# Graph network of four layers: basis coefficients made in the second layer's edge pass instead of the update stage

## The chip, the cores and the metric

One core of a Trainium2 chip runs the whole program in one launch. The metric is the device time in microseconds; the median of three runs stands in the table below.

## The reference

Four graph layers run one after the other on the same 6250 nodes of 128 features and the same 100,000 edges, each on a normalised input and with its result added to its input. The change touches what two of them need:

```
# second layer (attention), scores from tanh(x)
score = neighs @ high_atts - 0.5 * (neighs @ diff_atts)
m = segment_max(score, rows); e = exp(score - m[rows]); att = e / segment_sum(e)[rows]
out = segment_sum(neighs * att)
# third layer (relations in bases)
a = w_comp[etypes]            # 100,000 edges x 8 bases, 64 relations
msg = sum over b of a[:, b] * (x[src] @ weight[b]);  msg = msg * norm
out = segment_sum(msg, dst) + h_bias + x @ loop_weight
```

The basis coefficients are `a * norm`: eight numbers for each edge, from its relation and its weight. They depend on no layer's result, only on the inputs, and are read first in the third layer's edge pass.

## The kernel before

The program is a row of stages, each with its own buffers and semaphores. At a stage's end all engines meet at a barrier, SP clears the stage's semaphores, and all go on. Each engine works through its own instructions in the order in which the code lists them; nothing reorders them between engines but the semaphores that they wait for. The stages that matter here:

- `middle`, the update stage of the first layer (a gated update of all nodes, two normalisations, then the second layer's table of node rows). It begins with the basis coefficients. ScalarE puts the relation of each edge into `rel`, TensorE turns it, and SP stores it to memory as `rel_rows`. Then 49 steps (`STEPS`) of 16 tiles follow: ScalarE's queue loads eight rows of `rel_rows` to each half of the partitions (L1371), VectorE compares them with the relation's number, which gives flags (`relation_hots`, L1445), TensorE multiplies the flags with three pieces of `w_comp` (L1278, eight matmuls), VectorE adds up the pieces out of the accumulators (L1451) and multiplies with the edges' weights (L1454), and SP stores the result to `coef` (L1252). The update proper starts behind that on VectorE and TensorE. GpSimd has its own work in this stage: `scatter_by_source` (L224) writes 312 columns (`BEFORE_COUNTS`) of the edge list, sorted by source, to memory.
- `build_adjacency`, which counts edges by matmuls. GpSimd does the other 470 columns of the scatter in it.
- `edges1`, the edge pass of the second layer. Its 832 tiles of edges are taken in 208 groups of four. GpSimd gathers the four tiles' node rows (L217) into a ring of eight groups (`R1`), and takes a place of the ring again when TensorE has made its sums. The other engines run `for_groups`: a loop whose turn holds eight groups, one step for each, with stages at fixed lags. In step k ScalarE makes the scores of group k (L1604), the exponentials of k-1 (L1611), scales the sums of k-3 (a small exponential, L1616, then four copies, L1622) and copies the weights of k-2 (L1630). VectorE accumulates the four sums of group k-4 into the nodes' windows (L1701), and between these makes the maxima of k-1 (L1661), the masks of k+1 (L1653), the deviations of k-1 (L1668) and the running maxima and ratios of k-2 (L1678 to L1688). Ahead of each step's accumulations VectorE's queue loads five window numbers from memory on the chip into registers (`load_windows_of`, L1010). TensorE turns the scores (L1722) and weights (L1729) and makes the products (L1737). SP has one transfer in the pass.

In the rows below, `edge`, `mid` and `acc` are names of several stages' buffers with the numbers left out.

Of the kernel before, what the change touches and what calls it, by code (L numbers as in the profile page):

```python
# [6 lines left out]
BF16 = mybir.dt.bfloat16  # L7
F16 = mybir.dt.float16
I32 = mybir.dt.int32
# [400 lines left out]
def prologue(nc, A, D, K, region):  # L410

    with Scope(nc, "pro") as s:
# [72 lines left out]
        of_row = s.sb("of_row", [P, 3, HOT], I32)  # L485
# [676 lines left out]
def middle(nc, A, D, K, region):  # L1162
# [8 lines left out]
    with Scope(nc, "mid") as s:  # L1171
        comp, rest = s.sb("comp", [P, BASES]), s.sb("rest", [P, BASES])
        piece, pieces = s.sb("piece", [P, BASES, 3], BF16), s.sb("pieces", [P, 2, BASES * 3], BF16)
        rel = s.sb("rel", [P, DT], BF16)
        coef = s.sb("coef", [P, 2, 2, BATCH_TILES // 2, BASES])
        half_of, rel_number = s.sb("half_of", [P, 1]), s.sb("rel_number", [P, 1])
# [22 lines left out]
        relrow = [t[:, :].bitcast(BF16) for t in (z_, arg, new, out)]  # L1199
        relhot = [before_gru[:, first:first + 4 * P].bitcast(BF16) for first in (4 * TILES, 4 * TILES + 4 * P, 0)]  # L1200
# [11 lines left out]
        p_c, mixed = p_g[:, :, 0:BATCH_TILES * BASES * 3], [p_b[:, z * P:(z + 1) * P] for z in range(2)]  # L1212
        rel_turned = p_t[:, :, :].rearrange("p z c -> p (z c)")
        q = {n: s.sem(n) for n in ("comp_in", "split", "rel_staged", "rel_turned", "rel_copied", "rel_out", "relhot_done", "coef_sum", "mixed", "coef_done",
# [3 lines left out]
        coef_out = [s.sem(f"coef_out{z}") for z in range(2)]  # L1218
        relrow_in = [s.sem(f"relrow_in{z}") for z in range(4)]
# [12 lines left out]
        def _(sp):  # L1232
# [21 lines left out]
            for z in range(2):  # L1254
                sp.wait_ge(coef_out[z], 16 * len(range(z, STEPS, 2)))
# [11 lines left out]
        def _(pe):  # L1267
# [5 lines left out]
            pe.wait_ge(q["split"], 2)  # L1273
            for n in range(STEPS):
                pe.wait_ge(q["relhot_done"], n + 1)
                wait(pe, q["mixed"], n - 3)
                for j in range(BATCH_TILES // 2):
                    m = pe.matmul(p_c[:, n % 4, j * 6 * BASES:(j + 1) * 6 * BASES], relhot[n % 3][:, j * P:(j + 1) * P],  # L1278
                                  pieces[:, :, :].rearrange("r h c -> r (h c)"), start=True, stop=True)
                m.then_inc(q["coef_sum"], 1)  # L1280

            pe.wait_ge(q["loaded"], 16 * LOADS)
            pe.wait_ge(q["coef_done"], STEPS)

# [76 lines left out]
        def _(act):  # L1361
# [4 lines left out]
            act.wait_ge(q["rel_out"], 32)  # L1366
            for n in range(STEPS):
                wait(act, q["relhot_done"], n - 3)
                for half in range(2):
                    first = n * BATCH_TILES + half * (BATCH_TILES // 2)  # L1370
                    act.dma_start(relrow[n % 4][half * RELS:(half + 1) * RELS, :],  # L1371
                                  D["rel_rows"][first:first + BATCH_TILES // 2, :].rearrange("(a t) s -> a (t s)", a=1).to_broadcast(
                                      [RELS, BATCH_TILES // 2 * P])).then_inc(relrow_in[n % 4], 16)

# [52 lines left out]
        def _(v):  # L1427
# [14 lines left out]
            def relation_hots(n):  # L1442
                v.wait_ge(relrow_in[n % 4], 32 * (n // 4 + 1))
                wait(v, q["coef_sum"], n - 2)
                v.tensor_scalar(relhot[n % 3], relrow[n % 4], rel_number[:, 0:1], None, ALU.is_equal).then_inc(q["relhot_done"], 1)  # L1445

            def coefficients(n):
                z = n % 2
                v.wait_ge(q["coef_sum"], n + 1)
# [1253 lines left out]
```

## Time and profile before

| | us |
|---|---|
| median of 3 runs (6746.28 to 6768.46) | 6760.3 |
| the profiled execution | 6760.43 |
| its span on the core | 6758.6 |

| stretch, us | what runs |
|---|---|
| 2122 to 2136 | update stage: relations staged and stored |
| 2136 to 2219 | update stage: basis coefficients |
| 2219 to 2582 | update stage: the update, normalisations, table |
| 2582 to 3256 | adjacency |
| 3256 to 4348 | second layer's edge pass |

Over the whole span TensorE is busy 72%, VectorE 70%, GpSimd 61% and ScalarE 39%. These shares are means over stages with different limits. What a change in one stage is worth is read from that stage: from which engine reaches the barrier last, and from what each engine waits for ahead of its instructions.

### The profile page before, as it was taken

Reading aid. Unit: us, or ns where it says so; the run is one execution under the profiler, and the core shown is the slowest. Engines: PE = TensorE matmul, PEld = TensorE weight load, DVE = VectorE, ACT = ScalarE, POOL = GpSimd, SP = SyncE. Lnnn points to the kernel's source line nnn. Section 1 sums busy time; section 2 is a strip of 40 time slices with the busy share of each in tenths; the row PEclk is TensorE's granted clock in tenths of the full one; section 3 lists DMA queues with packets and bytes.
Section 4 is the critical chain, followed back from the end, with each engine's and each line's share of the span. In section 5 each row is a group of like instructions: output and inputs, shape, how many; then the busy total and the mean of one; then the engine's idle time right before and its main releaser. Section 6 shows DMA issues by size and latency. Waiting matters only on the chain. (4 is left out here: it accounts for less than half of the span.)

```text
span 6758.6 us, 123704 instructions
## 1 busy us (share of the span) xinstructions
PE 4895.5 (72%) x28255; PEld 3582.7 (53%) x28255; DVE 4709.0 (70%) x14456; ACT 2668.4 (39%) x6109; POOL 4114.7 (61%) x4116
## 2 busy tenths in 40 slices
PE   7676865778996745777566655556777777799999
PEld 4334644678885421322355545434444446688878
DVE  9997795556666368998666666677788885544343
ACT  0000011344452121477677767501234552454544
POOL 7777776777776775776577777467777761101010
PEclk9886787999997877999776777689999998899999
DMA  1001233222223001122222222333334445576777
GB/s 52 3 3 33 78 97 85 55 55 54 55 55 103 24 20 42 57 89 95 70 53 53 53 53 54 41 94 93 105 119 132 141 139 190 189 278 236 266 262 248
DMA packets 341186, 663.15 MB, mean 98 GB/s; under 512 B 113029, under 2 KB 228345, under 8 KB 340218
## 3 DMA queue, kind: packets, MB, share of 16 engines
q1 hardware_dynamic: 132590, 345.14, 15.1%
q0 software_dynamic: 140160, 189.73, 12.7%
q10 hardware_dynamic: 67852, 121.43, 5.0%
q8 instruction: 252, 4.13, 0.3%
q14 instruction: 332, 2.72, 0.1%
HBM read 502.69 MB, written 153.29 MB: 97 GB/s over the span
## 5 line engine op out<-in xcount | busy, mean ns | idle before, releaser
L1935 POOL DMA_INDIRECT edge_rows<-tab,all_slots x784 | 892.3, 1138 | 359.4 <-issue 235.5
L217 POOL DMA_INDIRECT edge_rows<-tab,edge_slots x832 | 806.7, 970 | 325.0 <-issue 253.2
L224 POOL DMA_INDIRECT slots_s<-source_pays,source_row_s x782 | 761.8, 974 | 329.7 <-issue 247.2
L614 POOL DMA_INDIRECT slots_d<-all_slots,pro_row_d x782 | 760.2, 972 | 268.5 <-issue 247.2
L1994 PE MATMUL edge_cells<-edge_hot,edge_own 128*128 128x256 f32 x1960 | 655.0, 417 | 364.0 <-DVE edge_own L1975 333.6
L1073 POOL DMA_INDIRECT all_x<-tab_src,all_slots x784 | 744.4, 949 | 254.5 <-issue 238.6
L2579 PE MATMUL conv_p_o<-conv_cast,conv_high 128*128 128x512 f32 (+1 forms) x1911 | 729.9, 386 | 17.4 <-ACT conv_cast L2442 9.9
L2579 PE MATMUL conv_p_o<-conv_cast,conv_low 128*128 128x512 f32 (+1 forms) x1911 | 723.9, 383 | 0.0
L2321 PE MATMUL adj_cells<-adj_hot_joint,adj_hot_low 128*128 128x448 bf16 x1960 | 491.5, 360 | 307.8 <-DVE adj_hot_joint L2304 197.4
L1994 PEld LDWEIGHTS edge_cells<-edge_hot,edge_own 128*128 128x128 f32 x1960 | 303.1, 195 | 559.6 <-issue 516.0
L1962 DVE SCALAR_TENSOR_TENSOR edge_hot<-edge_numbers,all_slots,edge_coef 128x256 f32 x980 | 467.2, 477 | 177.8 <-issue 160.8
L1737 PE MATMUL edge_p_u<-edge_rows,edge_prob 128*128 128x129 f32 x1664 | 341.3, 368 | 329.8 <-ACT edge_prob L1630 329.8
L1097 DVE SCALAR_TENSOR_TENSOR acc_acc<-acc_acc,pair_keep,edge_p_a 128x130 f32 x980 | 342.8, 350 | 325.1 <-DVE acc_acc L1097 164.7
L2304 DVE TENSOR_SCALAR adj_hot_joint<-adj_numbers,adj_joint,adj_offset 128x896 bf16<-128x896 f16 x980 | 524.9, 536 | 0.3 <-issue 0.2
L1701 DVE SCALAR_TENSOR_TENSOR acc_acc<-acc_acc,edge_ratio,edge_scaled 128x129 f32 x832 | 289.8, 348 | 336.2 <-ACT edge_scaled L1622 334.6
L2321 PEld LDWEIGHTS adj_cells<-adj_hot_joint,adj_hot_low 128*128 128x128 bf16 x1960 | 188.7, 96 | 610.7 <-issue 552.1
L1737 PEld LDWEIGHTS edge_p_u<-edge_rows,edge_prob 128*128 128x128 f32 x1664 | 287.8, 260 | 396.7 <-ACT edge_prob L1630 351.1
L2416 POOL MEMSET all_h<- 128x6272 f32 x3 | 16.1, 5364 | 760.9 <-ACT conv_high L2467 760.9
L1123 PE MATMUL edge_p_h<-all_x,all_ident 128*128 x1960 | 392.7, 282 | 114.6 <-ACT all_x L1144 114.4
L1998 PE MATMUL edge_blocks<-all_h,edge_own 128*128 128x448 bf16 (+1 forms) x1960 | 450.2, 312 | 0.0
L1967 DVE TENSOR_SCALAR all_h<-all_h 128x672 bf16<-128x672 f16 x980 | 448.5, 458 | 0.0
L2579 PEld LDWEIGHTS conv_p_o<-conv_cast,conv_high 128*128 128x128 f32 x1911 | 362.1, 189 | 86.4 <-DVE conv_low L2500 10.1
(492 smaller groups left out, 11700.2 us busy)
## 6 DMA issues: line engine op xcount, KB each, us to landing
all_slots<-adjacency SPq DMA_DIRECT2D x126, 896.0 KB, 4.7
conv_ring<-adjacency SPq DMA_DIRECT2D x126, 896.0 KB, 4.7
adjacency<-adj_counts ACTq DMA_DIRECT2D x49, 896.0 KB
adjacency<-edge_counts ACTq DMA_DIRECT2D x49, 672.0 KB
sums<-edge_sums ACTq DMA_DIRECT2D x49, 512.0 KB
fin_sums<-sums SPq DMA_DIRECT2D x49, 512.0 KB, 4.6
edge_rows<-tab,edge_slots POOLq DMA_INDIRECT x832, 2.5
tab_src<-all_x SPq DMA_DIRECT2D x50, 260.0 KB
```

The lines of the kernel that those rows point to most:

```text
L217: pool.indirect_dma_start(out=rows[:, slot, j, :], out_offset=None, in_=table[:, :], in_offset=bass.IndirectOffsetOnAxis(ap=index, axis=0) ...
L224: pool.indirect_dma_start(out=D["slots_s"][:, :], out_offset=bass.IndirectOffsetOnAxis(ap=K["row_s"][:, c:c + 1], axis=0), in_=K["pays"][: ...
L614: pool.indirect_dma_start(out=D["slots_d"][:, :], out_offset=bass.IndirectOffsetOnAxis(ap=row_d[:, c:c + 1], axis=0), in_=payd[:, c, :], i ...
L1073: pool.indirect_dma_start(out=rows[:, (g % R0) * G + j, :], out_offset=None, in_=D["tab_src"][:, :], in_offset=bass.IndirectOffsetOnAxis(a ...
L1737: m = pe.matmul(p_u[:, z, j // 2, (j % 2) * HW:(j % 2) * HW + H + 1], prob[:, z, j, :], rows[:, slot, j, 0:H + 1], start=True, stop=True)
L1935: pool.indirect_dma_start(out=rows[:, (g % R0) * G + j, :], out_offset=None, in_=D["tab2"][:, :], in_offset=bass.IndirectOffsetOnAxis(ap=s ...
L1962: o = v.scalar_tensor_tensor(hot[:, slot, j, :].rearrange("p (b d) -> p b d", d=SUB), numbers[:, ds(bucket, 1), :].to_broadcast([P, BASES, ...
L1994: pe.matmul(cells[:, ds(half, 1), 0:WIDE].rearrange("p a c -> p (a c)"), own[:, g % HOTS, j, 0:H], hot[:, g % HOTS, j, :], start=False, st ...
L1998: m = pe.matmul(blocks[:, ds(half, 1), c, 0:width].rearrange("p a c -> p (a c)"), own[:, g % HOTS, j, H:ROW2].bitcast(BF16), hot_joint[:, ...
L2304: v.tensor_scalar(hot_joint[:, j % HOTS, :], numbers[:, :], joint[:, ds(tile, 1)], offset[:, G * g + j:G * g + j + 1], ALU.subtract, ALU.i ...
L2321: m = pe.matmul(cells[:, ds(half, 1), c, 0:width].rearrange("p a c -> p (a c)"), hot_low[:, j % HOTS, :], hot_joint[:, j % HOTS, c * BANK_ ...
L2579: m = pe.matmul(at, part[:, HI_EACH * g + h, :].bitcast(F32R), counts[:, :, h, :].bitcast(F32R), start=(g == 0 and h == 0 and part is high ...
```

## The change

The 49 coefficient steps leave `middle` and enter `edges1`, two in each turn of eight groups: an odd step with the turn's first group and an even one with its fourth (`coef_steps`). In `edges1` SP loads the relation rows and stores the coefficients, VectorE makes the flags (`relation_hots`, in the step of groups 1 and 4 of the turn, after the running maxima), TensorE puts the eight matmuls ahead of a group's products, into columns of the same accumulator bank that the products leave free, ScalarE copies them out (`staged`, 384 columns, ahead of the scaling of that group), and VectorE adds up the pieces and weights them (`coefficients`) one step after the copy. The pieces and the relation numbers get buffers that live through the program. In `middle` SP and VectorE wait for `rel_rows` to be stored before they go on. One index buffer of the first stage moves into a larger buffer to make room. The diff, cut to its core:

```diff
@@ middle
-            for n in range(STEPS):
-                sp.wait_ge(q["coef_done"], n + 1)
-                sp.dma_start(D["coef"][:, n * (BATCH_TILES * BASES):(n + 1) * (BATCH_TILES * BASES)],
-                             coef[:, n % 2, :, :, :].rearrange("p h j b -> p (h j b)")).then_inc(coef_out[n % 2], 16)
+            sp.wait_ge(q["rel_out"], 32)
...
-            for n in range(STEPS):
-                pe.wait_ge(q["relhot_done"], n + 1)
-                wait(pe, q["mixed"], n - 3)
-                for j in range(BATCH_TILES // 2):
-                    m = pe.matmul(p_c[:, n % 4, j * 6 * BASES:(j + 1) * 6 * BASES], relhot[n % 3][:, j * P:(j + 1) * P],
...
-            relation_hots(0)
-            relation_hots(1)
-            for n in range(STEPS):
-                if n + 2 < STEPS:
-                    relation_hots(n + 2)
-                coefficients(n)
-
+            v.wait_ge(q["rel_copied"], 2)
+            v.wait_ge(q["rel_out"], 32)
@@ edges1
+        def coef_steps(at, body):
+
+            def stage(g, slot, turn):
+                for odd, first in ((1, 0), (0, 3)):
+                    n = 2 * turn - odd
+                    if slot == first + at and (not isinstance(n, int) or 0 <= n < STEPS):
+                        body(n, odd, turn)
+
+            return stage
...
+            def relation_rows(n, z, turn):
+                wait(sp, q["relhot_done"], n)
+                for half in range(2):
+                    sp.dma_start(relrow[half * RELS:(half + 1) * RELS, z, :],
...
+            for_groups(sp, [(0, coef_steps(0, relation_rows)), (4, coef_steps(0, coefficients_out))], R1)
+            sp.wait_ge(q["coef_out"], 16 * STEPS)
...
+            def coefficients_staged(n, z):
+                wait(act, q["mixed"], n)
+                act.activation(staged[:, :, :], p_u[:, z, :, spare:spare + SUMS], ACT.Copy).then_inc(q["coef_staged"], 1)
...
             def scale_sums(g, slot, turn):
...
                 act.wait_ge(q["sums"], g + 1)
 
+                coef_steps(0, lambda n, odd, turn: coefficients_staged(n, z))(g, slot, turn)
                 wait(act, q["added"], G * (g - 1))
...
+            def relation_hots(n, z, turn):
+                v.wait_ge(relrow_in[z], 32 * turn if z else 32 * (turn + 1))
+                wait(v, q["coef_sum"], n)
+                v.tensor_scalar(relhot[:, z, :], relrow[:, z, :], K["rel_number"][:, 0:1], None, ALU.is_equal).then_inc(q["relhot_done"], 1)
+
+            def coefficients(n, z, turn):
+                v.wait_ge(q["coef_staged"], n + 1)
+                wait(v, q["coef_done"], n)
+                wait(v, q["coef_out"], 16 * n)
+                v.tensor_reduce(mixed[:, :], staged[:, :, :].rearrange("p c (n k) -> p (c n) k", k=3), AX, ALU.add).then_inc(q["mixed"], 1)
+                v.wait_ge(q["mixed"], n + 1)
+                v.tensor_tensor(coef[:, z, :, :, :], mixed[:, :].rearrange("p (j h b) -> p h j b", h=2, b=BASES),
...
-                           (2, running_maxima)], R1)
+                           (2, running_maxima), (0, coef_steps(1, relation_hots)), (4, coef_steps(0, coefficients))], R1)
...
+            def coefficient_sums(n, odd, z):
+                pe.wait_ge(q["relhot_done"], n + 1)
+                for j in range(BATCH_TILES // 2):
...
             def products(g, slot, turn):
...
                 wait(pe, q["scaled_done"], g - 1)
+                coef_steps(0, lambda n, odd, turn: coefficient_sums(n, odd, z))(g, slot, turn)
                 for j in range(G):
```

In what follows a step's number is its place in a turn of the loop, from 0 to 7. With the lags of the code the flags stand in steps 1 and 4, matmuls and copy in steps 3 and 6, reduction and weighting in steps 4 and 7.

VectorE in the edge pass, from the end of one step to the begin of the next, before (`edge1_ratio` is the last result of a step, `all_regs` holds the window numbers, `acc1_acc` the nodes' sums):

```order
L1688 TENSOR_TENSOR edge1_ratio<-edge1_newmax,edge1_lastmax 128x4
L1010 ISA
L1010 TENSOR_LOAD all_regs
L1701 ISA
L1701 SCALAR_TENSOR_TENSOR acc1_acc<-acc1_acc,edge1_ratio,edge1_scaled 128x129
L1661 TENSOR_REDUCE edge1_tmax<-edge1_p_v 128x4
```

The same place now, at the end of step 4:

```order
L1673 TENSOR_TENSOR edge1_ratio<-edge1_newmax,edge1_lastmax 128x4
L1676 ISA
L1678 TENSOR_SCALAR edge1_relhot<-edge1_relrow,all_rel_number 128x1024
L165 REGISTER_ALU
L1684 TENSOR_REDUCE edge1_mixed<-edge1_staged 128x128
L1686 ISA
L1686 TENSOR_TENSOR edge1_coef<-edge1_mixed,all_slots 128x128
L1011 ISA
L1011 TENSOR_LOAD all_regs
L1701 ISA
L1701 SCALAR_TENSOR_TENSOR acc1_acc<-acc1_acc,edge1_ratio,edge1_scaled 128x129
```

Flags, reduction and weighting stand between the ratio and the register load; in step 1 only the flags do, in step 7 only the other two.

ScalarE in the edge pass, one step, before:

```order
L1611 ACTIVATE edge1_dev<-edge1_dev 128x512
L1616 ACTIVATE edge1_ratio<-edge1_ratio 128x8
L165 REGISTER_ALU
L1622 ACTIVATE edge1_scaled<-edge1_p_u,edge1_ratio 128x129 x4
L1630 ACTIVATE edge1_prob<-edge1_p_t 128x512
```

Now, in steps 3 and 6:

```order
L1591 ACTIVATE edge1_dev<-edge1_dev 128x512
L1600 ACTIVATE edge1_ratio<-edge1_ratio 128x8
L1595 ACTIVATE edge1_staged<-edge1_p_u 128x384
L165 REGISTER_ALU
L1607 ACTIVATE edge1_scaled<-edge1_p_u,edge1_ratio 128x129 x4
L1615 ACTIVATE edge1_prob<-edge1_p_t 128x512
```

The copy of the coefficient sums stands between the small exponential and the four scalings that VectorE waits for.

VectorE at the head of the update stage, before (`mid_pieces` are the pieces of `w_comp`; flags, reduction and weighting go on in this way for 49 steps):

```order
L1440 COPY mid_pieces<-mid_piece 64x24 x2
L1445 TENSOR_SCALAR all_x<-mid_update,mid_rel_number 128x1024
L1445 TENSOR_SCALAR all_x<-mid_arg,mid_rel_number 128x1024
L1445 TENSOR_SCALAR all_x<-mid_new,mid_rel_number 128x1024
L1451 TENSOR_REDUCE mid_p_b<-mid_p_g 128x128
L1454 TENSOR_TENSOR mid_coef<-mid_p_b,all_slots 128x128
```

Now:

```order
L1410 COPY all_pieces<-mid_piece 64x24 x2
L1414 TENSOR_SCALAR all_x<-all_iota 128x32
L1416 MEMSET mid_new 128x224 x2
L1416 MEMSET mid_out 128x224 x2
L1419 TENSOR_SCALAR mid_new<-all_x,all_pid 128x32 x2
```

The update's own preparation follows the pieces directly.

## Rows read from the trace of the kernel before

**Rows 1.** Busy time (and count) of each engine in two stretches, clock, DMA.

```profile
core 0: us, PE busy (x) PEld busy (x) DVE busy (x) ACT busy (x) POOL busy (x), PEclk, DMA share, GB/s
2136.00:2220.00 84.00, 24.53 (x392) 18.13 (x392) 58.76 (x152) 0.00 (x0) 64.17 (x66) 0.50 0.66 188
...
3256.00:4350.00 1094.00, 663.00 (x3332) 550.38 (x3332) 736.47 (x2322) 747.49 (x2289) 806.67 (x832) 0.72 0.26 52
```

**Rows 2.** GpSimd in order of time: start, us, instruction, idle before and its releaser.

```profile
2525.29 0.95 POOL L224 DMA_INDIRECT slots_s<-source_pays,source_row_s  x1 [0.30 <-issue]
...
2582.67 0.95 POOL L224 DMA_INDIRECT slots_s<-source_pays,source_row_s  x1 [56.42 <-POOLq L129]
```

**Rows 3.** Update stage, transfers: two issues in time, one with KB and landing.

```profile
2132.65 1.15 ACTq L1371 DMA_DIRECT2D mid_update<-rel_rows  x2
...
2564.61 0.38 SPq L1259 DMA_DIRECT2D tab<-acc_acc  x1
...
tab<-acc_acc SPq DMA_DIRECT2D x1, 3300.0 KB, 14.3
```

**Rows 4.** Coefficient lines: count, ns min/median/max, first and last start, shapes.

```profile
L1445 DVE TENSOR_SCALAR all_x<-mid_update,mid_rel_number x13: 477/479/512, 2136.3 to 2215.9; 128x1024 bf16<-128x1024 bf16 x13
...
L1451 DVE TENSOR_REDUCE mid_p_b<-mid_p_g x49: 546/558/560, 2139.4 to 2217.8; 128x128 f32<-128x384 f32 x49
...
L1454 DVE TENSOR_TENSOR mid_coef<-mid_p_b,all_slots x49: 290/292/293, 2140.0 to 2218.8; 128x128 f32<-128x128 f32 x49
```

**Rows 5.** The pass's gathers, by line; idle time with its times.

```profile
L217 POOL DMA_INDIRECT edge_rows<-tab,edge_slots x832: 940/944/1468, 3259.3 to 4318.2; - x167
...
  issue: 253.2, 831
```

**Rows 6.** VectorE in time: the nine first accumulations around one turn's eight steps.

```profile
3836.16 0.35 DVE L1701 SCALAR_TENSOR_TENSOR acc_acc<-acc_acc,edge_ratio,edge_scaled 128x129 f32 x1 [1.98 <-ACT edge_scaled L1622]
...
3841.11 0.35 DVE L1701 SCALAR_TENSOR_TENSOR acc_acc<-acc_acc,edge_ratio,edge_scaled 128x129 f32 x1 [1.43 <-ACT edge_scaled L1622]
...
3846.28 0.35 DVE L1701 SCALAR_TENSOR_TENSOR acc_acc<-acc_acc,edge_ratio,edge_scaled 128x129 f32 x1 [1.70 <-ACT edge_scaled L1622]
...
3851.45 0.35 DVE L1701 SCALAR_TENSOR_TENSOR acc_acc<-acc_acc,edge_ratio,edge_scaled 128x129 f32 x1 [1.40 <-ACT edge_scaled L1622]
...
3856.47 0.35 DVE L1701 SCALAR_TENSOR_TENSOR acc_acc<-acc_acc,edge_ratio,edge_scaled 128x129 f32 x1 [1.50 <-ACT edge_scaled L1622]
...
3861.70 0.35 DVE L1701 SCALAR_TENSOR_TENSOR acc_acc<-acc_acc,edge_ratio,edge_scaled 128x129 f32 x1 [1.69 <-ACT edge_scaled L1622]
...
3866.70 0.35 DVE L1701 SCALAR_TENSOR_TENSOR acc_acc<-acc_acc,edge_ratio,edge_scaled 128x129 f32 x1 [1.48 <-ACT edge_scaled L1622]
...
3871.81 0.35 DVE L1701 SCALAR_TENSOR_TENSOR acc_acc<-acc_acc,edge_ratio,edge_scaled 128x129 f32 x1 [1.58 <-ACT edge_scaled L1622]
...
3877.31 0.35 DVE L1701 SCALAR_TENSOR_TENSOR acc_acc<-acc_acc,edge_ratio,edge_scaled 128x129 f32 x1 [1.98 <-ACT edge_scaled L1622]
```

**Rows 7.** VectorE and ScalarE in time, one earlier step of the pass.

```profile
3815.54 0.35 DVE L1701 SCALAR_TENSOR_TENSOR acc_acc<-acc_acc,edge_ratio,edge_scaled 128x129 f32 x1 [1.50 <-ACT edge_scaled L1622]
...
3816.67 0.70 DVE L1653 TENSOR_TENSOR edge_other<-all_iota,edge_slots 128x512 f32<-128x512 f32 x1
...
3817.56 0.68 DVE L1668 TENSOR_TENSOR edge_dev<-edge_tmax,edge_p_v 128x512 f32<-128x512 f32 x1
...
3818.27 0.63 ACT L1611 ACTIVATE edge_dev<-edge_dev 128x512 f32<-128x512 f32 x1 [0.18 <-DVE edge_dev L1668]
...
3819.11 1.15 ACT L1622 ACTIVATE edge_scaled<-edge_p_u,edge_ratio 128x129 f32<-128x129 f32 x4
...
3820.44 0.35 DVE L1701 SCALAR_TENSOR_TENSOR acc_acc<-acc_acc,edge_ratio,edge_scaled 128x129 f32 x1 [1.41 <-ACT edge_scaled L1622]
```

**Rows 8.** A step's last vector instruction, and its register load by line.

```profile
3859.84 0.16 DVE L1688 TENSOR_TENSOR edge_ratio<-edge_newmax,edge_lastmax 128x4 f32<-128x4 f32 x1
...
L1010 DVEq TENSOR_LOAD <-all_regs x1: 1181/1181/1181, 3860.0 to 3860.0; - x1
```

More of the change, by code:

```diff
@@ L1365, in _ @@
             act.activation(rel_t[0:DT - 6 * P, 6 * P:7 * P], rel_turned[0:DT - 6 * P, 6 * P:7 * P], ACT.Copy).then_inc(q["rel_copied"], 1)
-            act.wait_ge(q["rel_out"], 32)
-            for n in range(STEPS):
[L1368 to L1373, printed above, removed]
             def even(b, u):
@@ L1578, in edges1, with coefficients_out @@
                                    "carried", "lastmax_done", "ratio_in", "ratio_done", "scaled_done", "added",
-                                   "changes", "reset_sum")}
+                                   "changes", "reset_sum", "relhot_done", "coef_sum", "coef_staged", "mixed", "coef_done", "coef_out")}
+        relrow_in = [s.sem(f"relrow_in{z}") for z in range(2)]
+        SUMS = BATCH_TILES // 4 * 2 * BASES * 3
+        spare = 2 * HW
+        assert spare + SUMS <= 512 and STEPS == 2 * (GROUPS // R1 - 2) + 1
         gathered = [K["pool_sems"].pop() for _ in range(R1)]
         block = s.block()
+        def coef_steps(at, body):
[5 more added lines that the diff above has]
+            return stage
         @block.sync
         def _(sp):
+            def relation_rows(n, z, turn):
+                wait(sp, q["relhot_done"], n)
+                for half in range(2):
+                    sp.dma_start(relrow[half * RELS:(half + 1) * RELS, z, :],
+                                 D["rel_rows"][ds(n * BATCH_TILES + half * (BATCH_TILES // 2), BATCH_TILES // 2), :].rearrange(
+                                     "(a t) s -> a (t s)", a=1).to_broadcast([RELS, BATCH_TILES // 2 * P])).then_inc(relrow_in[z], 16)
+            def coefficients_out(n, z, turn):
+                sp.wait_ge(q["coef_done"], n + 1)
+                sp.dma_start(D["coef"][:, ds(n * (BATCH_TILES * BASES), BATCH_TILES * BASES)],
+                             coef[:, z, :, :, :].rearrange("p h j b -> p (h j b)")).then_inc(q["coef_out"], 16)
             sp.dma_start(slots[:, 0:TILES, :], D["slots_s"][0:SLOTS, :].rearrange("(p t) f -> p t f", t=TILES)).then_inc(q["loaded"], 16)
+            for_groups(sp, [(0, coef_steps(0, relation_rows)), (4, coef_steps(0, coefficients_out))], R1)
+            sp.wait_ge(q["coef_out"], 16 * STEPS)
         @block.gpsimd
@@ L1730, in turn_weights @@
                 m.then_inc(q["turned"], 1)
+            def coefficient_sums(n, odd, z):
+                pe.wait_ge(q["relhot_done"], n + 1)
+                for j in range(BATCH_TILES // 2):
+                    c, k = j // (BATCH_TILES // 4), j % (BATCH_TILES // 4)
+                    m = pe.matmul(p_u[:, z, c, spare + k * 6 * BASES:spare + (k + 1) * 6 * BASES], relhot[:, odd, j * P:(j + 1) * P],
+                                  K["pieces"][:, :, :].rearrange("r h c -> r (h c)"), start=True, stop=True)
+                m.then_inc(q["coef_sum"], 1)
             def products(g, slot, turn):
```

42 lines of the change are left out of this document (11 added, 31 removed).

## The prediction

> **What bounds the kernel now.** I read three views: the busy times by stretch, then for each of the two stretches that the change touches the instructions of GpSimd and VectorE in order of time, then single lines of code.
>
> The coefficients are made from 2136 to 2220 us, at the head of the update stage. In that stretch VectorE is busy 58.8 of 84 us and TensorE 24.5 us with 392 matmuls, 0.063 us each [rows 1]. The flags take 0.48 us a step, the reduction 0.56 and the weighting 0.29, 49 steps, the last weighting starting at 2218.8 us [rows 4]. This looks like 86 us on the path. But GpSimd runs its own list beside it: it scatters the source table without a pause and has issued its last scatter of the stage at 2525.29 us, done at 2526.24; then it stands 56.42 us at the stage's barrier until 2582.67 [rows 2]. So the stage ends with the others, by 56 us, and GpSimd is next.
>
> The edge pass of the second layer, 3256 to 4350 us, is the other side. VectorE is busy 736 of 1094 us, ScalarE 747, TensorE 663, GpSimd 807 [rows 1]: by the shares, a third of VectorE is free. GpSimd's 832 gathers start from 3259.3 to 4318.2 us and its idle time is 253.2 us in 831 pieces, all put to issue, 0.30 each: it never waits for a free buffer, so the gathers set the pace [rows 5]. That is (4318.2 - 3259.3) / 831 = 1.274 us a gather, and 32 of them, the eight groups of one turn of the loop, take 40.8 us.
>
> How far behind is VectorE? One turn, from 3836.16 to 3877.31 us, has eight steps of one group [rows 6]. Before the first accumulation of each step VectorE is idle 1.4 to 2.0 us, and the view puts this down to ScalarE's scaled sums. The values tell otherwise: 1.98, 1.43, 1.40 and 1.50 come back at the same places of the turn, and 1.41 in a step 20 us earlier [rows 7]. What fills the gap is VectorE's own queue: the load of five window numbers into registers takes 1.18 us and starts at 3860.0, directly after the step's last vector instruction at 3859.84 [rows 8]. So this idle time isn't free: it is a serial part of VectorE's step. I take 1.40 as the floor of an ordinary step. The four steps that idle longer (1.70, 1.69, 1.48, 1.58) have 0.85 us of real waiting together, so the floor of a turn is 41.15 - 0.85 = 40.3 us. Against the gathers' 40.8 that leaves half a microsecond in eight groups. Gathers and VectorE are nearly level.
>
> **The update stage.** Removed: 49 flags, reductions and weightings on VectorE, 392 matmuls, 98 loads issued by ScalarE, 49 stores by SP. VectorE now only waits for the relation rows to be in memory; ScalarE issues its first load of them at 2132.65 us [rows 3], so they have landed by then. VectorE goes on at 2132.7 in place of 2218.8 + 0.3 = 2219.1: 86.4 us earlier. The stage's last transfer, the table written from 2564.61 us with 14.3 us to landing, ends at 2578.9 [rows 3] and would end at 2492.5. GpSimd's share of the scatters is unchanged (`BEFORE_COUNTS` is), so it is done at 2526.24 and the stage ends with it. From the landing at 2578.9 to the next scatter at 2582.67 are 3.8 us of barrier; added to 2526.24 that is 2530.0. **Gain: 2582.67 - 2530.0 = 52.7 us**, not 86; 34 us go to GpSimd. Bounds: 51 to 56 (a shorter barrier with ten semaphores fewer to clear, scatters a little quicker without the loads). The adjacency stage follows with the same work on every engine and only starts earlier.
>
> **The edge pass.** Two coefficient steps come into each turn. Counted from 0, VectorE gets the flags at the end of the turn's steps 1 and 4, the reduction and weighting at the end of 4 and 7; TensorE eight matmuls and ScalarE one copy of 384 columns in steps 3 and 6; SP three transfers for each. On VectorE all stand between the step's last ratio and the register load, so they push the load back.
>
> - Step 1: one more instruction handed over. The load need not wait for the flags to finish, since it started 0.16 us behind the start of the last instruction [rows 8]. Between 0.1 and 0.7 us (the flags' 0.48 in full with a hand-over); taken 0.22, nearest to the hand-over.
> - Step 4: hand-over 0.15, flags 0.40 (0.48 less an overlap of 0.08), reduction 0.56, then the weighting, which waits for the reduction and computes its address: from the end of ScalarE's scaling at 3820.26 to VectorE's start at 3820.44 such a wait with its address is 0.18 [rows 7]. Sum 1.29; between 1.0 and 1.75, the upper with the weighting's 0.29 in full.
> - Step 7: hand-over 0.22, reduction 0.56, 0.18: 0.96; between 0.7 and 1.3.
>
> Together 2.47 us a turn (1.8 to 3.75). The reduction now reads what ScalarE copied instead of the accumulators. In this pass a subtraction that reads accumulators and a comparison that reads none take 0.68 and 0.70 us over 512 columns [rows 7], so I keep 0.56. The Trainium skill (VectorE: DVE Perf Modes, the section on the TRN2 errata) gives a vector instruction a fixed 120 cycles with an accumulator source and 58 without, at 0.96 GHz; by it each reduction would be 0.065 us shorter and the sum 3 us lower. The two rows here don't show that difference, and the row decides.
>
> ScalarE's copy lies on the other ring, VectorE to ScalarE and back. In the step from 3815.54 to 3820.44 the exponentials start 0.03 us after the deviations end (3817.56 + 0.68), the scaled sums 0.84 later, run 1.15, and VectorE starts 0.18 after: 4.90 us with nothing free [rows 7]. The copy goes in ahead of the scaling. Its price lies between the 0.29 of one scaling of 129 columns (1.15 for four) and the 0.63 of the exponentials' 512 [rows 7]; by size 0.47. The ring is then 5.37. Step 3 has 5.0 now (gap 1.50), so it grows by 0.36; step 6 has 4.9, so by 0.47. Together 0.83 (0.3 to 1.2).
>
> TensorE's eight matmuls, 0.5 us, go ahead of the products, which ScalarE needs only after its exponentials; the engine is 61% busy [rows 1], I cost them at nothing. If that cover is gone they cost 49 x 0.5 = 24 us. SP has nothing else to do in the pass. Its row loads must land before the flags that read them: in the update stage the loads issued from 2132.65 us were used by flags at 2136.3, 3.6 us later [rows 3, 4], and here at least two groups, 10 us, lie between.
>
> Sum: the floor of a turn goes from 40.3 to 40.3 + 2.47 + 0.83 = 43.6 us. That is above the gathers' 40.8, so VectorE becomes the bound and GpSimd starts to wait for free buffers. **Loss: 2.8 us a turn, 24 turns, 67 us.** With the bounds the floor is 42.4 to 45.3: a loss of 38 to 108 us. The head of the pass holds one step of the 49 and its tail none; I leave both as they are.
>
> **Sum.** -52.7 + 67 = +14 us. The profiled execution took 6760.43 us (span 6758.6), the median is 6760.3: the forecast is 6774 us.
>
> **Rivals.** What a measurement of this kernel can tell from no change is 0.3%, 20 us: 6740 to 6781.
>
> 1. *The pass hides it.* The added 2.7 us of vector work a turn would go into idle time of 12 us a turn, the gathers stay the bound and only the 52.7 remain: 6708 us. For it: the shares, and that the view names ScalarE as releaser. Against it: the gaps of equal length and the register load that fills them. It needs 0.5 us a turn or less on the path. With partial cover (up to 32 us lost) it is faster than 6740. Chance 0.1.
> 2. *VectorE pays in full*, which ends on the slow side. If the register load starts only when the engine has finished what it was handed, the flags cost 0.7, 1.75 and 1.3 us at the three places, 3.75 in all, with 0.83 on ScalarE's ring a floor of 44.9: 4.1 us a turn, 98 us, +46, 6806 us. It decides from 3.05 us a turn (73 us lost). For it: nothing in the trace shows a load behind an instruction of 0.5 us in this loop. Against it: the 0.16 us after a start. A lesser form, a matmul burst or a hand-over dearer than taken, ends between 6781 and 6806. Chance 0.35.
> 3. *The stage gains nothing* because something else of the update stage ends late (a load that used to be long past). The rest would stand alone: 6827 us. Every load of the stage is issued by 2133 and used after; I give it 0.02, within the slow side.
>
> **Chances.** The forecast with what lies near it, 6740 to 6781, has 0.55; faster 0.1, slower 0.35. The range for 8 in 10 leaves out the fully hidden case below and the last of the full price above: 6738 to 6808.
>
> **What would show it.** Right: GpSimd's barrier wait after 2526 us is a few microseconds and the next scatter starts near 2530; the edge pass is some 67 us longer; GpSimd now has waits for TensorE's sums; the gap before the first accumulation is longer after steps 1, 4 and 7 by about 0.2, 1.3 and 1.0 us; the periods of steps 3 and 6 are near 5.4. Wrong: a pass of 1094 us with GpSimd never waiting (rival 1); a register load that starts only behind the end of the flags (rival 2); a next scatter that is not near 2530. Nothing after 4350 us should change in length.

## The result, and the profile after

| | us |
|---|---|
| median before, on the same chip | 6760.7 |
| median of the changed kernel (6777.35 to 6783.2) | 6779.9 |
| ratio, with its 95% interval | 1.003 (1.0021 to 1.004) |
| profiled execution's span, before and after | 6758.6, 6780.6 |

The kernel became 19 us slower. The stages of the two profiled executions, from one barrier to the next (each boundary is the end of GpSimd's drain at L129, behind which SP clears the stage's semaphores):

| stage | before | after | difference | forecast |
|---|---|---|---|---|
| up to the update stage | 2120.6 | 2122.4 | +1.9 | 0 |
| update stage | 458.8 | 416.3 | -42.5 | -52.7 |
| adjacency | 673.9 | 675.9 | +2.1 | 0 |
| edge pass of the second layer | 1093.8 | 1153.5 | +59.7 | +67 |
| the rest | 2411.6 | 2412.4 | +0.8 | 0 |

**The update stage.** GpSimd in order of time, in the changed kernel (start, us, instruction, idle before and its releaser):

```profile
2530.26 0.96 POOL L224 DMA_INDIRECT slots_s<-source_pays,source_row_s  x1 [0.30 <-issue]
2541.53 0.96 POOL L224 DMA_INDIRECT slots_s<-source_pays,source_row_s  x1 [10.30 <-POOLq L129]
```

The 56.42 us that GpSimd stood at the barrier [rows 2] are 10.30 now, so it is the engine that ends the stage: SP, the last of the others, is through at 2496.8. But 10.3 is not "a few". The same wait by its queue's own instructions, one answer for the line L127 in the changed kernel and one in the kernel before (count, ns min/median/max, first and last start):

```profile
L127 POOLq DRAIN  x1: 22402/22402/22402, 2516.1 to 2516.1; - x1
```

```profile
L127 POOLq DRAIN  x1: 22376/22376/22376, 2511.1 to 2511.1; - x1
```

The drain is what GpSimd's queue does ahead of the barrier. After, it ends at 2516.1 + 22.4 = 2538.5, which is 7.25 us behind the end of the last scatter (2531.22). Before, it ended at 2533.5, again 7.25 behind 2526.24. It was in the trace of before, covered by the 56 us.

**The edge pass.** Gathers by line (832 of them, then the idle time ahead of them by what ended it):

```profile
L217 POOL DMA_INDIRECT edge_rows<-tab,edge_slots x832: 942/947/1472, 3220.9 to 4333.1; - x167
...
  issue: 237.9, 780
  DMA edge_slots<-slots_s: 73.7, 1
  PE edge_p_u L1746: 54.9, 51
```

Before, all 831 pieces of idle time were issue [rows 5]. Now 51 gathers wait for TensorE's sums, that is, for a free buffer. VectorE in order of time, one turn: the nine first accumulations around its eight steps, and of the added instructions those of steps 1 and 4, with the ratio ahead of them (compare [rows 6]):

```profile
3792.98 0.36 DVE L1701 SCALAR_TENSOR_TENSOR acc_acc<-acc_acc,edge_ratio,edge_scaled 128x129 f32 x1 [2.07 <-issue]
...
3796.36 0.15 DVE L1673 TENSOR_TENSOR edge_ratio<-edge_newmax,edge_lastmax 128x4 f32<-128x4 f32 x1
3797.94 0.35 DVE L1701 SCALAR_TENSOR_TENSOR acc_acc<-acc_acc,edge_ratio,edge_scaled 128x129 f32 x1 [1.43 <-ACT edge_scaled L1607]
...
3801.25 0.16 DVE L1673 TENSOR_TENSOR edge_ratio<-edge_newmax,edge_lastmax 128x4 f32<-128x4 f32 x1
3801.47 0.49 DVE L1678 TENSOR_SCALAR edge_relhot<-edge_relrow,all_rel_number 128x1024 bf16<-128x1024 bf16 x1
3803.04 0.35 DVE L1701 SCALAR_TENSOR_TENSOR acc_acc<-acc_acc,edge_ratio,edge_scaled 128x129 f32 x1 [1.08 <-ACT edge_scaled L1607]
...
3808.21 0.35 DVE L1701 SCALAR_TENSOR_TENSOR acc_acc<-acc_acc,edge_ratio,edge_scaled 128x129 f32 x1 [1.40 <-ACT edge_scaled L1607]
...
3813.48 0.37 DVE L1701 SCALAR_TENSOR_TENSOR acc_acc<-acc_acc,edge_ratio,edge_scaled 128x129 f32 x1 [1.79 <-ACT edge_scaled L1607]
...
3816.87 0.16 DVE L1673 TENSOR_TENSOR edge_ratio<-edge_newmax,edge_lastmax 128x4 f32<-128x4 f32 x1
3817.18 0.49 DVE L1678 TENSOR_SCALAR edge_relhot<-edge_relrow,all_rel_number 128x1024 bf16<-128x1024 bf16 x1
3817.58 0.55 DVE L1684 TENSOR_REDUCE edge_mixed<-edge_staged 128x128 f32<-128x384 f32 x1
3818.30 0.29 DVE L1686 TENSOR_TENSOR edge_coef<-edge_mixed,all_slots 128x128 f32<-128x128 f32 x1 [0.17 <-DVE edge_mixed L1684]
3819.87 0.35 DVE L1701 SCALAR_TENSOR_TENSOR acc_acc<-acc_acc,edge_ratio,edge_scaled 128x129 f32 x1 [1.28 <-issue]
...
3824.81 0.35 DVE L1701 SCALAR_TENSOR_TENSOR acc_acc<-acc_acc,edge_ratio,edge_scaled 128x129 f32 x1 [1.41 <-ACT edge_scaled L1607]
...
3829.99 0.35 DVE L1701 SCALAR_TENSOR_TENSOR acc_acc<-acc_acc,edge_ratio,edge_scaled 128x129 f32 x1 [1.71 <-ACT edge_scaled L1607]
...
3836.69 0.35 DVE L1701 SCALAR_TENSOR_TENSOR acc_acc<-acc_acc,edge_ratio,edge_scaled 128x129 f32 x1 [2.06 <-issue]
```

3836.69 - 3792.98 = 43.7 us, and nearly every turn of the loop is that long (43.0 to 44.0), where turns before varied from 39.7 to 41.7. The register load of the step with flags alone, by line:

```profile
L1011 DVEq TENSOR_LOAD <-all_regs x1: 1191/1191/1191, 3801.6 to 3801.6; - x1
```

It starts at 3801.58, 0.11 us behind the start of the flags at 3801.47 and not behind their end at 3801.96.

The steps' lengths, as medians over the loop's turns (for before the least of each step, which is its floor, since the gathers stretch the others), here and in the experiments that changed them:

| step | 0 | 1 | 2 | 3 | 4 | 5 | 6 | 7 | sum |
|---|---|---|---|---|---|---|---|---|---|
| before, least | 4.90 | 4.88 | 5.16 | 4.96 | 4.88 | 4.88 | 4.88 | 5.45 | 40.0 |
| changed | 4.96 | 5.09 | 5.17 | 5.27 | 6.37 | 4.94 | 5.19 | 6.71 | 43.7 |
| load of eight | 4.89 | 4.89 | 4.89 | 5.27 | 5.78 | 4.91 | 5.18 | 5.96 | 41.8 |
| copy behind | 4.96 | 5.09 | 5.17 | 4.92 | 6.40 | 4.93 | 4.89 | 6.59 | 42.9 |
| maxima first | 4.83 | 5.38 | 5.11 | 5.07 | 6.24 | 4.84 | 5.68 | 6.36 | 43.5 |

### The profile page after: what moved, and what is told of

Read it like the earlier page. It is cut to its first block and busy times, and to the rows that moved or that the text cites. A ratio compares the mean times of both kernels' runs of the same rounds, so it can differ in the third digit from the quotient of the medians.

```text
span 6780.6 us, 124292 instructions
## 1 busy us (share of the span) xinstructions
PE 4889.7 (72%) x28255; PEld 3620.4 (53%) x28255; DVE 4716.6 (70%) x14456; ACT 2674.4 (39%) x6158; POOL 4140.0 (61%) x4116
## 5 line engine op out<-in xcount | busy, mean ns | idle before, releaser
L217 POOL DMA_INDIRECT edge_rows<-tab,edge_slots x832 | 820.3, 986 | 366.5 <-issue 237.9
L1746 PE MATMUL edge_p_u<-edge_rows,edge_prob 128*128 128x129 f32 x1664 | 357.7, 381 | 332.8 <-ACT edge_prob L1615 332.8
L1746 PEld LDWEIGHTS edge_p_u<-edge_rows,edge_prob 128*128 128x128 f32 x1664 | 304.7, 274 | 383.1 <-ACT edge_prob L1615 323.3
```

The costliest lines, as they stand in the source:

```text
L217: pool.indirect_dma_start(out=rows[:, slot, j, :], out_offset=None, in_=table[:, :], in_offset=bass.IndirectOffsetOnAxis(ap=index, axis=0) ...
L1746: m = pe.matmul(p_u[:, z, j // 2, (j % 2) * HW:(j % 2) * HW + H + 1], prob[:, z, j, :], rows[:, slot, j, 0:H + 1], start=True, stop=True)
```

## Experiments

Eleven kernels ran, in groups on chips whose kernel before took 6752, 6747 and 6748 us. So they are compared by their ratio to the kernel before on the same chip, and by stage lengths of their profiles. The last three rows of the table of steps are from three of them. The changed kernel ran once more beside the last group:

> The changed kernel once more, beside the kernel of two separate loads and the kernel before on the same chip: 1.003 times the kernel before (1.002 to 1.004), the update stage 415 to 417 us and the edge pass 1150 to 1156.

It took 1.0042 (1.0027 to 1.0056), with 414.1 us in the update stage and 1153.1 in the pass: the pass comes back within half a microsecond, the ratio and the update stage lie a little outside what was expected.

### The update stage

Its half of the change alone: the steps leave the update stage, and the edge pass gets none of them.

```diff
-            for_groups(sp, [(0, coef_steps(0, relation_rows)), (4, coef_steps(0, coefficients_out))], R1)
+            for n in range(STEPS):
+                sp.dma_start(D["coef"][...], coef[:, 0, ...]).then_inc(q["coef_out"], 16)
-                           (2, running_maxima), (0, coef_steps(1, relation_hots)), (4, coef_steps(0, coefficients))], R1)
+                           (2, running_maxima)], R1)
```

> The update stage's half of the change alone: the coefficient steps are gone from the update stage and aren't made anywhere else; the edge pass has none of them, and zeros are stored in their place from its head (49 stores by SP). The coefficients of the third layer are so left out. Theory: the update stage is 42.5 us shorter, as in the changed kernel (its end set by GpSimd's scatters and the emptying of its queue), and the pass keeps the gathers' pace, 1094 us: 6718 us (6714 to 6724). The pass's half alone is then the rest, 6780 - 6718 = 62 us. Rival: part of the 59.7 us by which the pass grew comes with its earlier start (buffers moved, transfers of the scatters still under way) and not with the coefficient steps: then this kernel is slower than that, up to 6740.

6721.2 us, ratio 0.9955 (0.9939 to 0.9972). The stage took 416.1 us, as in the changed kernel, so what its removal is worth doesn't depend on the pass. But by the ratio this kernel is only 30 us under the kernel before, where 42 were expected. The pass took 1101.1 us, 7 more than before, with gathers that never wait (831 pieces of issue, as in [rows 5]). Passes without such waits vary by more than that, as is shown below. So the rival isn't excluded for some 7 of the 59.7 us; the other 52 come with the coefficient steps.

Then GpSimd's share of the scatters, in the changed kernel:

```diff
-BEFORE_COUNTS = 2 * EC // 5
+BEFORE_COUNTS = 280
```

> The changed kernel with 280 in place of 312 scatter columns in the update stage, and so 502 in place of 470 in the adjacency stage. Theory: the update stage now ends with GpSimd (its queue is empty at 2538.5 us, the other engines are through at 2496.8). 32 columns at 1.30 us are 41.6 us, so both then end near 2497 and the stage is 41.7 us shorter; in the adjacency stage GpSimd is through 65 us before the others, which hides the 32 columns there: 6780 - 42 = 6738 us. Rival A: the scatters slow the adjacency stage by what they leave in the update stage (shared transfers): 6780, or between. Rival B: the 7.3 us from the last scatter's end to GpSimd's empty queue is not part of the path and other work ends the stage: nothing changes, 6780.

Ratio 0.9972 (0.9962 to 0.9982), against the 1.003 of the changed kernel 0.6% or 39 us less. The stage is 375.9 us, 40.3 less, and the adjacency stage 676.0, unchanged with 32 more scatters in it. Both rivals fall: GpSimd's scatters and its drain are the end of the update stage, and in the next stage they are hidden. Together with the 42.5 us of the change this is 82.8 of the 86.4 us by which the prediction has VectorE start earlier.

### The edge pass

If the register load is a serial part of VectorE's step, a longer instruction ahead of it should hide it. First the maxima were put there:

```diff
-            for_groups(v, [(4, sum_of(0)), (1, maxima), (4, sum_of(1)), (-1, others), ...
+            for_groups(v, [(1, maxima), (4, sum_of(0)), (4, sum_of(1)), (-1, others), ...
```

> The changed kernel, with one stage of VectorE's step in the edge pass moved: the maxima (a reduction of 0.68 us) now stand ahead of the register load and the first accumulation, not behind them. No instruction is added or left out. Theory: VectorE's step sets the pace (43.7 us a turn), and 1.18 us of each step is the register load, which starts 0.11 us behind the start of the instruction ahead of it. Behind the maxima 0.57 us of the load are hidden, where the ratio hides 0.05: 0.5 us a step, 4 us a turn. VectorE's floor is then 39.7 us, under the gathers' 40.8, so the pass falls to the gathers' pace: 2.9 x 24 = 69 us less, about 6711 us, or up to 6723 if the late landings of the last gathers (8.5 us) show again as in the kernel before. Rival A: the loop is bound by the ring through ScalarE, which the copy lengthened (steps 3 and 6): the six other steps may shorten, but the maxima only change places: at most 20 us less, 6760 or more. Rival B: the register load waits for the engine to be empty: no change, 6780.

My theory missed: 1.0028 (1.0017 to 1.0039), a pass of 1147.7 us, 5.8 less, where 69 were forecast. VectorE in that kernel, in order of time:

```profile
3815.69 0.85 DVE L1701 SCALAR_TENSOR_TENSOR acc_acc<-acc_acc,edge_ratio,edge_scaled 128x129 f32 x2 [0.91 <-issue]
3816.45 0.68 DVE L1638 TENSOR_TENSOR edge_other<-all_iota,edge_slots 128x512 f32<-128x512 f32 x1
...
3818.64 0.15 DVE L1673 TENSOR_TENSOR edge_ratio<-edge_newmax,edge_lastmax 128x4 f32<-128x4 f32 x1
3818.89 0.69 DVE L1646 TENSOR_REDUCE edge_tmax<-edge_p_v 128x4 f32<-128x512 f32 x1
3820.47 0.35 DVE L1701 SCALAR_TENSOR_TENSOR acc_acc<-acc_acc,edge_ratio,edge_scaled 128x129 f32 x1 [0.88 <-ACT edge_scaled L1607]
```

The idle time before the accumulation did fall, from 1.4 to 0.9. What it gained was paid again at two places. The maxima start 0.25 us behind the ratio, and the load stands behind them: from ratio to accumulation 1.83 us, where a step without flags took 1.58 (3796.36 to 3797.94 above). And in their old place the maxima had filled the wait between two accumulations: with them, first accumulation to masks took 1.13 us (3815.54 to 3816.67 in [rows 7]), without them still 0.76. In all a plain step is only 0.1 us shorter. Steps 1 and 6 grew besides, and step 3 in half of the turns, since the maxima, and the load behind them, now wait for the transposed scores (idle time of VectorE ahead of the maxima from 3300 to 4260 us):

```profile
  PE edge_p_v L1722: 30.9, 45
```

So most of the idle time that was filled by an instruction from elsewhere wasn't gained here: the place that it left opened up. The same move in the kernel before:

> The kernel before, with the same move of the maxima ahead of the register load. Theory: in the kernel before the gathers set the pace of the edge pass (40.8 us a turn against VectorE's 40.0), so 0.5 us a step taken from VectorE is worth nothing there: 6757 to 6761 us. Rival: VectorE was already the bound in the kernel before, and the gathers only looked unhindered: 4 us a turn, 24 turns, 96 us less, 6665 us; a half-bound case lies between.

1.0018 (1.0008 to 1.0028): no gain, rather 12 us lost, with a pass of 1099.7 us, 6 more. The gathers there have 831 pieces of idle time, all issue.

Next the load itself. It takes five numbers from one short of a multiple of four. Two other ways, in the changed kernel: eight from a multiple of four, of which the last five are used; and one number and four by two loads.

```diff
+    if before and not isinstance(g, int):
+        at = ds(g * G - G, 2 * G)
...
+    if before and not isinstance(g, int):
+        windows = list(windows)[G - before:]
```

> The changed kernel; VectorE's register load in the edge pass takes eight window numbers from a multiple of four (the group ahead and this one), and uses the last five, where it took five from one short of a multiple. A load of eight numbers on VectorE in a later stage takes 0.745 us, the load of five 1.184. Theory: two chains of about the same length set a plain step, VectorE's own (its vector work and the load) and the ring through ScalarE (accumulation, deviations, exponentials, scaling, accumulation: 4.88 us, with the copy 5.19 and 5.27 in steps 6 and 3). A load 0.44 us shorter then shortens steps 4 and 7 (6.37 and 6.71) by 0.44 each, and the plain ones only to the ring's 4.88: a turn of 42.2 us in place of 43.7, 1.5 x 24 = 36 us less, 6744 us. Rival A: VectorE's own chain alone sets every step: 3.5 us a turn, down to the gathers' pace, 69 us less, 6711. Rival B: the price of a load goes by something other than count and place (1.18 us stays): no change, 6780.

0.9984 (0.9974 to 0.9994), a pass of 1109.2 us, 44 less where 36 were forecast; the load takes 0.60 us and not the 0.745 expected.

```diff
+    parts = [at] if not before or isinstance(g, int) else [ds(g * G - before, before), ds(g * G, G)]
+    for part in parts:
```

> The changed kernel with VectorE's register load of five numbers split in two, one number and four, the four from a multiple of four. A load of four takes 0.343 us elsewhere on VectorE. Theory: two short loads take under 0.8 us together with what lies between them, in place of 1.18; the turn then falls as with the eight numbers, by 1.2 to 1.9 us to 41.8 to 42.5, 29 to 46 us less: 6734 to 6751 us. Rival: each load has a fixed cost of which the one of five holds only one: two cost 1.2 us or more and the time stays or grows: 6780 or above.

0.9982 (0.9972 to 0.9993), a pass of 1115.0 us, 38 less. The loads by line, first of the eight, then of the one and the four (ns min/median/max):

```profile
L1013 DVEq TENSOR_LOAD <-all_regs x208: 344/598/1328, 3239.1 to 4314.9; - x104
```

```profile
L1014 DVEq TENSOR_LOAD <-all_regs x400: 308/344/1195, 3240.3 to 4323.3; - x134
```

Eight numbers are loaded in half the time of five (0.60 against 1.18). In the second line short and long loads alternate: a single number costs 0.31 us, four cost 0.34. The Trainium skill (DMA: Bandwidth & Descriptors, Latency and other measured facts) gives such a load a floor of some 0.6 us; the loads of one and of four are below it, and the measurement decides.

The table of steps shows the second chain. With the load of eight, 0.59 us shorter, steps 4 and 7 fall by 0.59 and 0.75, but steps 0, 1, 2 and 5 only to 4.89 to 4.91, and 3 and 6 not at all. 4.89 is the ring from VectorE through ScalarE and back that the prediction read as 4.90 from [rows 7]. So in a plain step VectorE's own chain and the ring are of nearly one length, and shortening one leaves the other.

The copy on that ring was tested by itself, behind the four scalings:

```diff
-                coef_steps(0, lambda n, odd, turn: coefficients_staged(n, z))(g, slot, turn)
                 wait(act, q["added"], G * (g - 1))
...
                 a.then_inc(q["scaled_done"], 1)
+                coef_steps(0, lambda n, odd, turn: coefficients_staged(n, z))(g, slot, turn)
...
+                coef_steps(2, lambda n, odd, turn: pe.wait_ge(q["coef_staged"], n + 1))(g, slot, turn)
```

> The changed kernel with ScalarE's copy of the coefficient sums behind the four scalings of its group, not ahead of them; TensorE waits for the copy before it writes that accumulator bank again, two groups later. Theory: the copy lengthens the ring from VectorE through ScalarE in steps 3 and 6 (5.27 and 5.19 us, without it 4.96 and 4.88), and behind the scalings it is off the ring: 0.62 us a turn, 24 turns, 15 us less, 6765 us. Rival: steps 3 and 6 are as long for VectorE's own work; no change, 6780. Other rival: the copy now delays ScalarE's weights, and TensorE's products with them; then longer than 6780.

1.0021 (1.0012 to 1.0031); by this ratio alone the gain isn't apart from the changed kernel's 1.003. The profile is clearer: a pass of 1136.6 us, 16.9 less where 15 were forecast, and steps 3 and 6 at 4.92 and 4.89, their floor of before. TensorE's eight matmuls are still in these steps, so they cost nothing.

Now both chains at once: the masks, which nothing of the same step waits for, go last in the step, ahead of the load, and the deviations take their place, which shortens the ring.

```diff
-            for_groups(v, [(4, sum_of(0)), (1, maxima), (4, sum_of(1)), (-1, others), (4, sum_of(2)), (1, deviations), (4, sum_of(3)),
-                           (2, running_maxima), (0, coef_steps(1, relation_hots)), (4, coef_steps(0, coefficients))], R1)
+            for_groups(v, [(4, sum_of(0)), (1, maxima), (4, sum_of(1)), (1, deviations), (4, sum_of(2)), (2, running_maxima), (4, sum_of(3)),
+                           (0, coef_steps(1, relation_hots)), (4, coef_steps(0, coefficients)), (-1, others)], R1)
```

> The changed kernel with VectorE's step of the edge pass in another order: accumulation, maxima, accumulation, deviations, accumulation, running maxima and ratios, accumulation, then flags and coefficients where there are any, and the masks of the next group last, ahead of the register load. No instruction is added or left out. Theory: both chains get shorter: the ring by 0.87 us (the deviations no longer stand behind the masks), VectorE's own by about 0.3 us a plain step (the masks' 0.69 us cover the load, the small steps of the running maxima cover the wait between two accumulations); the flags are no longer hidden behind the load (0.3 us more in steps 1 and 4). Sum of a turn about 40.3 to 41.5 us, so the gathers' pace of 40.8 or just above: 2.2 to 2.9 us a turn, 53 to 69 us less, 6711 to 6727 us. Rival A: as with the maxima moved, waits that the old order hid (the transposed scores, the accumulations of one window) come in their place: 6770 to 6780. Rival B: the masks of the next group come so late that ScalarE's scores wait for them: over 6780.

0.9974 (0.9964 to 0.9984), 0.56% or 38 us under the changed kernel; a pass of 1104.8 us, 48.7 less. Its gathers never wait for a buffer:

```profile
  issue: 253.2, 831
```

The pass is back at the gathers' pace, with all coefficient steps in it. It gained less than the 53 to 69 forecast, as a pass at that pace has the slow end again: the eight steps behind the loop took 50.8 us, as 50.0 in the kernel before, where the changed kernel took 38.3.

The same order with the load of eight, in the kernel before:

> The kernel before with the two edits of the edge pass that helped the changed kernel: the masks last in VectorE's step, and the register load of eight numbers. Theory: here the gathers set the pass (40.8 us a turn), and a shorter step on VectorE only lets it stand closer behind them: no change, within 0.2% of the kernel before, the pass 1094 to 1100 us. So the gain of the same edits in the changed kernel is the price of the coefficient steps taken back, and not a gain of their own. Rival: the edits are worth something by themselves, 0.5% or more faster.

1.0008 (0.9998 to 1.0018): no change in the time. The pass took 1087.4 us, 7 under the least expected. These edits have no worth of their own; they only take back what the coefficient steps cost. All three edits in the changed kernel:

> The changed kernel with three edits together: the order with the masks last, the register load of eight numbers, and 280 scatter columns in the update stage. Theory: the update stage is 40 us shorter, as with the columns alone; the edge pass has a floor of about 38 us a turn on VectorE and so falls to the gathers' pace of 40.8: 69 us less than the changed kernel's, or 57 where the late landings of the last gathers show again. 6780 - 40 - 57 to 69 = 6671 to 6683 us, under both kernels. Rival: the pass stays bound by the engines at over 42 us a turn: 6700 or more.

6686.7 us, ratio 0.9912 (0.9892 to 0.9932): 59 us under the kernel before, 80 under the changed one, the best of all. The update stage is 374.5 us, the pass 1099.8. The 6671 to 6683 asked for were on another chip's scale; by the ratio the gain of 80 is less than the forecast 97 to 109, for the slow end and for the gathers' own pace, which varied.

## Why the prediction was right, and where it was not

Forecast 6774 us with 6738 to 6808, measured 6779.9: the sign, the size and the new bound of the pass came out, +14 forecast for +19 between the medians and +22 between the two profiled spans. That it came so near is partly luck: the update stage gained 10.2 us less than forecast, the pass lost 7.3 us less, and the two errors nearly cancel; the stages that were left at nothing added 4.8.

- **What bounds the kernel before.** Gathers and VectorE nearly level in the pass: right. The floor of a turn is 40.0 where 40.3 was read; a shorter step is worth nothing in the kernel before (the run with both edits; moving the maxima shortened a plain step of the changed kernel by only 0.1 us, so that run says little).
- **The update stage, -52.7 forecast, -42.5 measured.** That GpSimd ends it was right. The step that failed is "so GpSimd is done at 2526.24 and the stage ends with it": its queue is empty only 7.25 us later, and that drain was in the trace of before, hidden by the wait. Another 3 us are the scatters: from the first start (2123.96) to the last end (2531.22) 407.3 us, where before it was 404.2; in all eight profiled kernels with 312 scatters and no coefficient steps beside them they took 405.1 to 407.3, in the three with such steps 404.2 to 404.8. Why they take longer wasn't tried. The bounds of 51 to 56 were too narrow for both. The last 3.06 us of barrier were near the 3.8 forecast.
- **VectorE's terms.** Step 1: 0.22 forecast, 0.21 measured. Step 4: 1.29 forecast, 1.49; its flags start 0.31 us behind the ratio (3816.87 to 3817.18) where 0.15 was allowed, then 0.40, 0.72 and 0.12 to the load, near their terms. Step 7: 0.96 forecast, 1.26. There the three terms came out (from the ratio at 3833.36 to the load at 3834.94 are 1.58 us, 0.96 more than the 0.62 at the same place before); but the load itself, at the loop's end, takes 1.25 to 1.32 us once in every turn where all others take 1.18 to 1.20, and the first accumulation starts 0.45 us behind it, where before it was 0.33. So the hand-over of step 4 was undersized, and step 7 has a term that the prediction left at nothing. Why that load is longer wasn't tried. All loads of the changed kernel and of the kernel before (ns min/median/max):

```profile
L1011 DVEq TENSOR_LOAD <-all_regs x208: 343/1184/1319, 3244.3 to 4364.6; - x104
```

```profile
L1010 DVEq TENSOR_LOAD <-all_regs x208: 340/1184/1195, 3280.9 to 4343.4; - x104
```

- **ScalarE's terms.** 0.36 and 0.47 forecast for steps 3 and 6, 0.31 and 0.31 measured: the copy takes 0.49, but the first scaling starts only 0.38 to 0.39 us behind the copy's start, and the ring is 4.88 and not 4.90. Oversized.
- **The sum of a turn.** 43.6 forecast, 43.7 measured, partly by errors that cancel: the floor 0.3 too high, ScalarE 0.2 too high, VectorE 0.5 too low, and 0.1 by which steps 0, 2 and 5 grew and were not charged.
- **The pass, +67 forecast, +59.7 measured.** The mean turn of the loop went from 40.79 to 43.68 us; 2.89 us over 24 turns are 69, and the head added 2. The tail was to stay as it is, and that missed: the eight steps behind the loop take 38.3 us and not 50.0. The last gathers land late, after 8.5 us where others take 2.5 (DMA issues of the kernel before, 4283 to 4345 and 3600 to 3700 us; KB aside, the last number is us to landing):

```profile
edge_rows<-tab,edge_slots POOLq DMA_INDIRECT x28, 8.5
...
edge_rows<-tab,edge_slots POOLq DMA_INDIRECT x80, 2.5
```

  In the changed kernel the last ones land as late (4317 to 4366 us):

```profile
edge_rows<-tab,edge_slots POOLq DMA_INDIRECT x14, 8.2
```

  Before, ScalarE's scores have 8 waits in the tail; in the changed kernel no wait of the scores is left there. The view puts the 8 down to issue, so that they are for the landings is inferred: two of them end 0.08 us behind a landing that the trace records (4304.14 and 4323.85, behind 4304.06 and 4323.77). In the changed kernel GpSimd waits for free buffers, so the gathers are a full ring ahead, and its tail of 38.3 us shows nothing of the late landings. ScalarE's waits there, before:

```profile
ACT edge_score L1604 <- issue: 19.8, 8, 3.2
```

  The other runs go the same way: in all six kernels whose gathers never wait for a buffer these eight steps take 50.0 to 53.2 us, in the seven whose gathers do, 38.2 to 38.9.
- **The reduction's source.** It reads no accumulator now. Its median went from 0.558 [rows 4] to 0.547 us. By an estimate from the fixed cycles in the Trainium skill (VectorE: DVE Perf Modes, the section on the TRN2 errata) it would be 0.065 us shorter; the trace shows 0.011, so keeping 0.56 was nearer.
- **The rivals.** That the pass hides the steps fell with its 59.7 us and the waiting gathers. That VectorE pays in full fell with the load that starts 0.11 us behind the flags; the time alone doesn't part it from the forecast, as 6779.9 lies 1 us under the 6781 at which that rival was to begin. That the stage gains nothing fell with its 42.5.

Open: passes set by gathers alone took 1087 to 1105 us in the profiled executions, with the same 253 us of idle time. The gathers themselves differ: their busy time is 799.9 us in the shortest of these passes and 818.5 in the longest, since more of them take over 1 us (92 and 158 of 832) where the median is 0.944. What makes a gather take longer wasn't tried.

## What to carry to other kernels

Before a moved step is called hidden, add up the chain of the engine that receives it, with its register loads, and the ring through its neighbours: here VectorE's chain (40.0 us a turn) and the ring (8 times 4.89, or 39.1) stood 0.8 and 1.7 us under the 40.8 that the gathers take, so 3.7 us of added steps cost 2.9, and idle shares of a third meant nothing. An engine that waits longest at a barrier covers its own queue's last steps too; when its cover goes, they come into the path, so they belong in the sum. And when work leaves one stage, the split of the work that is now alone at its end should be set anew: 32 scatters moved gave 40 us, almost as much as the change itself took out.

## What the runs showed that was not expected

- A load of five window numbers costs VectorE's queue 1.18 us, one of eight from a multiple of four 0.60, one of four 0.34, one of one 0.31. At the loop's end of the changed kernel the load of five takes 1.30.
- GpSimd's queue is empty 7.25 us after the end of its last scatter, in every profiled kernel with 312 scatters; with 280 it was 8.8 and 6.7.
- Gathers at the end of the list take 8.5 us to land where others take 2.5, and 8.2 in the changed kernel. Why wasn't tried.
